# One group of 64 tiles per block: another layout of the adjacency in DRAM for a graph layer on eight cores

### Which function is being tuned?

```python
h = jnp.maximum(_layernorm(x, axis=-1), 0.0)
deg = jnp.sum(adj, axis=1, keepdims=True)
nb_agg = adj @ h / jnp.maximum(deg, 1.0)
out = jax.nn.relu(jnp.concatenate([h, nb_agg], axis=1) @ W.T)
x = x + out
```

### What does the change do?

The host lays each block out as one group of 64 tiles, so a partition's row is 128, 64, 32 or 32 KB long. The transfers keep their number, order and size, and `in_dram` takes their columns from the longer rows.

```diff
-LOADS = ((15, 15, 15, 19), (24, 24, 16), (32, 32), (28, 36))
+LOADS = ((64,), (64,), (64,), (64,))
 
 TRANSFERS = ((5,) * 12 + (4,), (8,) * 8, (16,) * 4, (16, 12, 9, 7, 5, 4, 4, 3, 2, 2))
```

### What does the profiler show before the change?

The page is one execution under the profiler, slowest core; times in us unless marked ns, Lnnn a source line. Parts: engine busy times, 40 slices in busy tenths (PEclk is TensorE's granted clock), DMA queues, the critical chain, the costliest instruction groups (busy, mean ns, idle before and its releaser), DMA issues.

```text
span 119.5 us, 1668 instructions; the slowest of 8 cores (117.6 to 119.5 us)
## 1 busy us (share of the span) xinstructions
PE 84.2 (70%) x700; PEld 41.8 (35%) x700; DVE 81.6 (68%) x98; ACT 11.9 (10%) x23; POOL 1.3 (1%) x13
## 2 busy tenths in 40 slices
PE   0000005999999999958678698975578976689991
PEld 0000003122422333312222335742244865668870
DVE  0000948968769689999999748599686099729842
ACT  4000282030120320000000021000000200010000
POOL 4000000000000000000000000000000000000000
PEclk9999999999999999999999999999999999999999
DMA  3969999999999999999999999999999999999700
GB/s 88 260 226 311 302 308 312 322 353 326 336 315 336 324 350 326 342 319 326 332 356 343 332 348 332 329 337 340 332 354 332 318 332 332 319 310 314 267 25 11
DMA packets 5910, 36.07 MB, mean 302 GB/s; under 512 B 912, under 2 KB 1680, under 8 KB 2448
## 3 DMA queue, kind: packets, MB, share of 16 engines
q1 hardware_dynamic: 5760, 35.92, 91.9%
q10 hardware_dynamic: 144, 0.07, 0.4%
HBM read 35.72 MB, written 0.26 MB: 301 GB/s over the span
## 4 chain that ended last, share of the span: by engine, by line
DMA 55%; PE 33%; DVE 6%; issue 2%; ACT 1%; SPq 0%; DVEq 0%
DMA ring<-adj 46%; PE agg L378 19%; PE quarters L395 12%; DMA x_sb<-x 9%; DVE acc L313 2%; DVE h L272 1%; DVE neg_mean L270 1%; PE agg L432 1%; PE h_tr L424 1%; PE proj L418 1%; DVE h L292 1%; PE deg L407 1%; ACT sq L215 1%; DVE neg_mean L271 0%; DVE tmp L337 0%
## 5 line engine op out<-in xcount | busy, mean ns | idle before, releaser
L378 PE MATMUL agg<-ring,h 128*64 128x128 f32 (+2 forms) x512 | 63.5, 384 | 12.3 <-DMA ring<-adj 12.2
L378 PEld LDWEIGHTS agg<-ring,h 128*64 128x64 f32 x512 | 31.8, 137 | 44.8 <-issue 22.5
L313 DVE TENSOR_TENSOR acc<-acc,ring 128x2048 f32<-128x2048 f32 (+5 forms) x20 | 42.2, 2111 | 5.5 <-DMA ring<-adj 4.3
L424 PE MATMUL h_tr<-ident,h 128*128 128x128 f32 x4 | 1.1, 427 | 19.3 <-DVE h L292 19.3
L313 DVE TENSOR_TENSOR acc<-ring 128x2048 f32<-128x2048 f32 (+2 forms) x4 | 9.2, 2288 | 6.6 <-DMA ring<-adj 6.6
L270 DVE TENSOR_REDUCE neg_mean<-x_sb 128x16 f32<-128x1024 f32 (+1 forms) x5 | 5.0, 999 | 12.0 <-DMA x_sb<-x 12.0
L395 PE MATMUL quarters<-ring,ones 128*32 128x512 f32 (+1 forms) x62 | 10.4, 560 | 0.5 <-ACT quarters_sb L243 0.5
L243 ACT COPY quarters_sb<-quarters 128x128 f32<-128x128 f32 (+2 forms) x4 | 1.5, 373 | 70.3 <-PE quarters L395 70.3
L424 PEld LDWEIGHTS h_tr<-ident,h 128*128 128x128 f32 x4 | 0.7, 216 | 19.2 <-issue 19.2
L280 DVE TENSOR_REDUCE var<-sq 128x16 f32<-128x1024 f32 (+1 forms) x5 | 5.0, 1004 | 3.4 <-ACT sq L215 3.4
L215 ACT ACTIVATE sq<-h 128x1024 f32<-128x1024 f32 (+1 forms) x5 | 4.4, 886 | 25.8 <-DVE h L272 25.8
(11 more groups left out here) (31 smaller groups left out, 19.7 us busy)
## 6 DMA issues: line engine op xcount, KB each, us to landing
ring<-adj SPq DMA_DIRECT2D x12, 1280.0 KB, 30.5
ring<-adj SPq DMA_DIRECT2D x14, 1024.0 KB, 26.3
x_sb<-x SPq DMA_DIRECT2D x1, 2048.0 KB, 11.3
ring<-adj SPq DMA_DIRECT2D x1, 768.0 KB, 28.4
ring<-adj SPq DMA_DIRECT2D x1, 576.0 KB, 26.5
ring<-adj SPq DMA_DIRECT2D x2, 256.0 KB, 18.1
ring<-adj SPq DMA_DIRECT2D x1, 448.0 KB, 25.6
ring<-adj SPq DMA_DIRECT2D x1, 320.0 KB, 23.1
```

The costliest lines, as they stand in the source:

```text
L313: nc.vector.tensor_tensor(acc[b][:, 0:width(i)], so_far, loaded(i), ALU.add).then_inc(loads_added, upto - counted[0])
L378: last = nc.tensor.matmul(agg[b][half * D:(half + 1) * D, 0:W], h[:, tile * D:(tile + 1) * D], loaded(i)[:, t * W:(t + 1) * W], start=(til ...
L424: last = nc.tensor.transpose(h_tr[:, m * P:(m + 1) * P], h[:, m * P:(m + 1) * P], ident[:, :])
```

### How long did it take before?

| | |
|---|---|
| time, median of 2 runs | 121.89 us (121.71 to 122.06) |
| the profiled execution's own time | 121.3 us |
| its span, slowest core | 119.5 us (cores 117.6 to 119.5 us) |
| granted TensorE clock, mean of each core | 0.993 to 1.000 |
| PE / DVE / ACT busy | 70% / 68% / 10% of the span |
| DMA queue q1 | 5760 packets, 35.92 MB, 91.9% of 16 engines' span |
| chain that ended last, by engine | DMA 55%, PE 33%, DVE 6% |

### Faster or slower?

The kernel now needs 1.4% more time.

The changed kernel takes 123.27 us (median of 11 runs, 122.52 to 123.84) where the kernel before takes 121.66 us (median of 10 runs, 121.00 to 122.06). The ratio is 1.0142, with a 95% interval of 1.0108 to 1.0176: the change makes the kernel 1.4% slower, 1.6 us between the medians. (Ratios here are estimated from all fast runs and so lie a little off the quotient of the medians.)

The account below looks back on a forecast made before the run. The prediction took the stream of the adjacency, with the 16 DMA engines full, to bound the kernel. With nothing removed and nothing added, it forecast 121.9 us, range 120.9 to 124.6 us.

Parts of the forecast that it names:

- likeliest case: Whole kernel: 121.9 us, the time staying within 2%, chance 0.75.
- the stream of the adjacency bounds the kernel: Whole kernel: TensorE and VectorE follow what lands, so a change to DRAM addresses alone acts only on the stream's rate.
- the share of the DMA engines: From 24 us on, the 16 DMA engines were said to stand at 0.99 to 1.01 in every listed stretch.
- the rate doesn't follow the distance between rows: Blocks 0 and 2: 332 GB/s at 30 and at 38 KB, 325 and 332 GB/s at 16 KB.
- nothing is removed and nothing added: Whole kernel: no instruction, transfer or byte added and the rate unchanged, so 121.9 us.
- the strongest way to slower: Block 0: pieces 128 KB apart hinder one another, 310 GB/s, 54.1 us instead of 50.5, kernel 125.5 us; chance 0.19.

### Why the prediction missed its likeliest case

A load of the adjacency takes one piece from each of 128 rows in DRAM, and its semaphore rises in 16 steps, called its 16 parts here; the pieces are 10 KB in block 0, the first half of the stream.

The main cause: the longer rows make all 128 pieces of a block 0 load begin at the same place within 8 KB. The 16 parts of a load then land further apart (4.3 us from first to last instead of 2.0 in the first load), and the stream loses rate. Block 0 alone as one group made the kernel 0.99% slower (interval 0.64 to 1.35%); the same with 2 KB of unread zeros behind each row, 130 KB apart instead of 128, was 0.21% slower (interval -0.05 to 0.46%), each beside the kernel before on its own chip. On one chip, block 0's loads took 46.18 us from first to last with rows 128 KB apart, 45.53 us with 130 KB and 45.56 us in the layout of before. A smaller part of the loss, 0.26% (0.05 to 0.46%) with blocks 1 to 3 changed alone, lies in block 3, and its cause isn't shown: with 2 KB more behind its rows it kept two thirds of the delay (0.61 of 0.92 us).

- **That the stream of the adjacency bounds the kernel, so that only its rate can change the time.** This held in the main. One reading under it was wrong: the share of the DMA engines was said to be 0.99 to 1.01 in every stretch listed, but it was 0.98 in 102 to 108 us, where block 3 ends in short transfers. Instructions and packets are the same in number after, and block 0's rate over 12 to 60 us fell from 332.1 to 326.4 GB/s. That makes 16.8 MB take 0.9 us more; the mean part of block 0's last load landed 0.75 us later.
- **That the rate doesn't follow the distance between rows, since 30, 38 and 16 KB gave the same.** This step failed. In block 0 the length of the rows indeed matters little, but its remainder by 8 KB does. 30 and 38 KB are both 2 KB short of a multiple of 8 KB, so the rows of a transfer begin at four different places within 8 KB. The 16 KB rows are a multiple of 8 KB, but they were read in pieces of 8 KB that begin on one, and such pieces lost nothing after the change either: over 60 to 102 us the rate was 333.5 GB/s before and 335.6 after. (Of the two stretches read for block 2, the later, 96 to 102 us, is half block 3: block 2's last load landed at 99.1 us by its mean part.) None of the three was pieces of 10 KB in rows of a multiple of 8 KB, which is what the change makes. That the piece's size is what saves blocks 1 and 2 is argued from these traces and not shown; block 0 in pieces of 8 KB wasn't tried.
- **That nothing is removed and nothing added, 121.9 us.** The sum lacked a term of 1.6 us. It measured 1.0142 (1.0108 to 1.0176), 123.27 us: within the range of 120.9 to 124.6 us and inside 2%, but beyond the noise. That it fell inside is owed to the effect being small and the range wide on the slow side; the reason given for no change was wrong. With block 0 changed alone it was 0.99%, with blocks 1 to 3 alone 0.26%; the two together agree with 1.42% within their intervals.
- **That the strongest way to slower is that at 128 KB the pieces read together fall on the same part of the memory, at 125.5 us.** The direction was right, and the price was about twice too high (3.6 us against 1.6 us). A common place within 8 KB fits such a picture, but no run shows what happens in the memory. A large power of two isn't the condition: with 136 KB between rows, and the other blocks' rows 8 KB longer too, the kernel was 2.57% slower (2.13 to 3.01%); with rows of 40 and 48 KB in block 0 it was 0.82% slower (0.47 to 1.17%), about half of it seen in block 0's rate. The Trainium skill, "DMA: Bandwidth & Descriptors", section "Latency and other measured facts", has such a loss at row distances of large powers of two, measured from 512 KiB up, and at 4 MiB it has 4 KiB more behind a row as the cure and 192 B as none. No run here has rows that far apart. At the distances of this kernel 2 KB more cured block 0 and 8 KB more made it worse, and the measurement decides: here the power of two isn't the condition.
- **That a transfer is done only with the last of its 16 parts** wasn't in the prediction at all. A load's 16 parts lay 4.3 us apart in the first load and 2.0 us before, so that beside the lost rate the last parts are late: at the kernel's end the mean part is 0.88 us later and the last part 1.35 us, as means of the cores.

What stays open: why the parts land further apart when the pieces begin alike, why 136 KB costs more than 128 KB, and why rows of 40 KB part the engines less (2.6 us in the first load) than 128 KB. Whether the step is 8 KB or 4 KB wasn't tried with rows 4 KB longer. The traces speak for 8 KB: the parts come together after every fourth load of block 0 (2.0, 2.9 and 3.2 us from first to last part in loads 3, 7 and 11, counted from 0), that is every 40 KB of a row, the least multiple of 10 and 8 KB. With a step of 4 KB it would be every 20 KB, with loads 1, 5 and 9 among them, and these have 4.5, 4.9 and 5.3 us. Open too is why block 3 is slower as one group: 13.37 us with rows 32 KB apart and 13.06 us with 34 KB, against 12.45 us in its two groups of before, all on one chip. The 0.61 us at 34 KB, less 0.19 us that blocks 1 and 2 gained, agrees in size with the 0.36% (0.07 to 0.65%) that remained with 2 KB behind the rows of all four blocks.

### What carries over to other kernels?

When a change moves data in DRAM alone, look at where the pieces of one transfer begin, not only at how far apart they lie: compare the row distance with the piece size, and if every row begins at the same place within 8 KB and the pieces aren't whole 8 KB, try a row 2 KB longer, and time each block by itself: what cured block 0 left most of the loss in block 3. A control taken from the same trace holds only if it shares the piece size with the case to be judged. For a stream that keeps the DMA engines full, read short stretches over all cores and the times of the 16 parts of a load; a mean rate over 12 us hid a swing between 306 and 361 GB/s.

### What did the runs show of the hardware that was not expected?

- With all pieces of a transfer beginning alike, four of the 16 parts of the first 1280 KB load landed apart from the other twelve, on all eight cores (on core 0, twelve by 14.6 us and four from 15.8 us on), and four loads of 10 KB pieces, 40 KB of each row, brought them together again (spreads of 4.3, 4.5, 4.3 and 2.0 us).
- For stretches of 6 us the stream went faster than before: 361 GB/s as the mean of the cores, against 337. The 332 GB/s of the kernel before isn't a ceiling of the DMA engines.
- The share of the DMA engines' time fell with the rate (from 1.000 to 0.986 over 12 to 60 us) although loads lay queued. What the engines did in between the trace doesn't show.
- The same kernel before took 118.58 to 121.66 us (medians) on the chips of these runs, a difference larger than the effect studied; only ratios on one chip can be compared.
